# Attention stage: a ring of four row-score banks, three single column-score banks, one exponential per head

**Trace summary.** One profiled execution on the slowest core, in us unless ns is written; L12 is line 12 of the kernel. 1 busy time (PEld: TensorE's weight loads), 2 busy tenths in 40 slices (PEclk: granted clock), 3 DMA queues, 4 the chain that ended last, 5 costly groups with the idle time before them and its releaser, 6 DMA issues. The chain is left out here.

```text
span 3151.8 us, 62365 instructions
## 1 busy us (share of the span) xinstructions
PE 3018.4 (96%) x15602; PEld 2389.3 (76%) x15603; DVE 2064.9 (66%) x3863; ACT 1580.5 (50%) x2084; POOL 864.8 (27%) x774
## 2 busy tenths in 40 slices
PE   8999999999899999999999969988999999999998
PEld 6755555555688899999999954436888999999997
DVE  5466666663677566666666658997775566666665
ACT  3244444444411466566665648744124556566664
POOL 0011110000011333333333323442113344433333
PEclk9999999999999999999999989998999999999999
DMA  6421122220311577767777550024016777777674
GB/s 202 129 58 42 42 51 54 56 71 1 128 41 53 144 178 178 169 166 176 180 181 173 118 151 14 27 67 141 31 49 172 180 180 180 173 180 175 170 178 78
DMA packets 140045, 373.49 MB, mean 119 GB/s; under 512 B 21920, under 2 KB 24736, under 8 KB 136352
## 3 DMA queue, kind: packets, MB, share of 16 engines
q1 hardware_dynamic: 87776, 245.58, 25.0%
q0 software_dynamic: 52160, 126.61, 21.4%
HBM read 274.84 MB, written 97.29 MB: 118 GB/s over the span
## 5 line engine op out<-in xcount | busy, mean ns | idle before, releaser
L2010 DVE TENSOR_TENSOR first_lo<-first_raw,first_hi x228 | 553.1, 2426 | 104.1 <-ACT first_hi L1948 104.1
L1948 ACT ACTIVATE first_hi<-first_raw x228 | 461.4, 2024 | 29.8 <-DMA first_raw<-in_expert_weights_dram 12.0
L740 ACT ACTIVATE b_probs<-b_p_cols 128x1024 f32<-128x1024 f32 (+1 forms) x320 | 269.2, 893 | 286.7 <-PE b_p_cols L860 285.6
L2003 DVE TENSOR_TENSOR g_hidden<-g_gate,g_p_up 128x352 f32<-128x352 f32 x230 | 119.9, 521 | 444.1 <-PE g_p_up L2077 444.1
L1959 ACT ACTIVATE g_y<-g_p_y,first_rows_in 128x512 f32<-128x512 f32 x230 | 158.1, 688 | 339.6 <-PE g_p_y L2093 339.6
L2075 PE MATMUL g_p_gate<-first_hi,first_rows_hi 128*128 (+1 forms) x920 | 316.7, 344 | 4.4 <-DVEq L2026 4.4
L1895 POOL DMA_INDIRECT mixed_rows<-g_y,first_ids_out x118 | 187.1, 1585 | 454.4 <-ACT g_y L1959 292.2
L773 DVE TENSOR_REDUCE b_part_max<-b_p_ring 128x1 f32<-128x512 f32 x362 | 232.5, 686 | 117.9 <-PE b_p_ring L845 116.1
L2076 PE MATMUL g_p_gate<-first_lo,first_rows_hi 128*128 (+1 forms) x920 | 298.6, 325 | 0.0
L1895 POOL DMA_INDIRECT out_dram<-g_y,first_ids_out x112 | 181.7, 1622 | 424.7 <-ACT g_y L1959 301.4
L2077 PE MATMUL g_p_gate<-first_hi,first_rows_lo 128*128 (+1 forms) x920 | 297.4, 323 | 0.0
(11 more groups left out here) (386 smaller groups left out, 6462.1 us busy)
## 6 DMA issues: line engine op xcount, KB each, us to landing
first_raw<-in_expert_weights_dram SPq DMA_DIRECT2D x248, 544.0 KB, 8.0
qk_hi<-a_hi SPq DMA_DIRECT2D x32, 256.0 KB, 2.6
qk_lo<-a_lo SPq DMA_DIRECT2D x32, 256.0 KB, 3.0
xn_rows<-f_xn SPq DMA_DIRECT2D x8, 1024.0 KB, 8.2
b_q_stack<-qk_hi SPq DMA_DIRECT2D x28, 256.0 KB
b_k_stack<-qk_hi SPq DMA_DIRECT2D x28, 256.0 KB
first_raw<-in_expert_weights_dram SPq DMA_DIRECT2D x2, 2176.0 KB, 8.6
resid<-in_x_dram SPq DMA_DIRECT2D x4, 1024.0 KB, 12.2
```

The costliest lines, as they stand in the source:

```text
L740: act.activation(probs[:, q, :, 0:w], p_cols[:, m % NCOL, :, 0:w], ACT.Exp, scale=SCALE).then_inc(probs_ready, 1)
L1948: act.activation(hi[:, bass.ds(place, PIECE)], raw[:, bass.ds(source, PIECE)], ACT.Copy).then_inc(split_hi_ready, 1)
L2010: v.tensor_tensor(lo[:, bass.ds(place, PIECE)], raw[:, bass.ds(source, PIECE)], hi[:, bass.ds(place, PIECE)].bitcast(F32), ALU.subtract).t ...
```

**Old kernel.**

| what | value |
|---|---|
| time, median of 3 runs | 3155.61 us (3148.34 to 3158.35) |
| profiled execution | 3153.54 us, span 3151.8 us |
| granted TensorE clock, mean of the span | 0.984 |
| granted TensorE clock, 172 to 749 us | 1.00 |
| 172 to 749 us (577.00 us): TensorE matmul busy | 569.48 us |
| the same: VectorE busy | 372.54 us |
| the same: ScalarE busy | 288.85 us |
| the same: GpSimd busy | 62.33 us |

**Reference program.**

```python
def _L0_attn_a_ref(x, w_project, w_out):
    qkv = jnp.einsum('bsd,od->bso', x, w_project).reshape(b, s, 3, 16, 32)
    q, k, v = jnp.transpose(qkv, (2, 0, 3, 1, 4))
    att = jnp.einsum('bhqd,bhkd->bhqk', q, k) / math.sqrt(32)
    att = jnp.where(causal[None, None, :, :], -1e9, att)   # causal: above the diagonal
    att = jax.nn.softmax(att, axis=-1)
    out = jnp.einsum('bhqk,bhkd->bhqd', att, v)
    out = jnp.transpose(out, (0, 2, 1, 3)).reshape(b, s, d)
    return jnp.einsum('bsd,od->bso', out, w_out)
x = x + _L0_attn_a_ref(_layernorm(x), w_project, w_out)
```

**Modification.** The eight banks are dealt out anew: four to the ring, three to the column scores as single banks used in turn by the heads, and one to `p_out`. The exponential, with its semaphore, is one per head instead of one per step. The matmul of each head waits for the exponential three heads back. Within a group of two steps the order is rows m, columns m, rows m+1, columns m+1, then the shift, the out and the products.

```diff
--- before.py
+++ after.py
@@ -549,24 +549,25 @@
     NSTEP = len(steps)
     DIAGONAL = [m for m, (j, kt) in enumerate(steps) if kt >= j * BT]
     assert len(row_steps) == NSTEP and last_step == LAST_STEP
-    NPROB, NCOL, NRING = 4, 2, 3
-    LAG = 2
-    assert NSTEP % NPROB == 0 and NSTEP % NCOL == 0
+    GROUP = 2
+    NPROB, NCOL, NRING = 2 * GROUP, 3, 4
+    NUNIT = NSTEP * HPAIR
+    LAG = GROUP
+    assert NSTEP % NPROB == 0
 
     max_at = {(last_step[j] - LEAD) % NSTEP: (j, j < 2) for j in range(NB)}
     shift_at = {m + 1: jn for m, jn in max_at.items()}
     copy_at = {(last_step[j] + LAG) % NSTEP: (j, j == NB - 1) for j in range(NB)}
-    turn_at = {m + 2: jp for m, jp in copy_at.items()}
+    turn_at = {m + GROUP: jp for m, jp in copy_at.items()}
     assert max(shift_at) + 1 < NSTEP and max(turn_at) + 1 < NSTEP
-    assert all(m % 2 == 0 for m in shift_at) and all(m % 2 == 1 for m in turn_at)
+    assert all(m % GROUP == GROUP - 2 for m in shift_at) and all(m % GROUP == GROUP - 1 for m in turn_at)
+    assert all(m % GROUP == GROUP - 1 for m in last_step)
     pair_order = []
-    for m in range(0, NSTEP, 2):
-        pair_order += [("row", m, h) for h in range(HPAIR)]
-        if m in shift_at:
-            pair_order.append(("shift", m, shift_at[m][0]))
-        pair_order += [("row", m + 1, h) for h in range(HPAIR)]
-        if m + 1 in turn_at:
-            pair_order.append(("out", m + 1, turn_at[m + 1][0]))
+    for first in range(0, NSTEP, GROUP):
+        of_group = range(first, first + GROUP)
+        pair_order += [("row", m, h) for m in of_group for h in range(HPAIR)]
+        pair_order += [("shift", m, shift_at[m][0]) for m in of_group if m in shift_at]
+        pair_order += [("out", m, turn_at[m][0]) for m in of_group if m in turn_at]
     pair_order.append(("out", NSTEP, NB - 1))
     pair_at = {(kind, m, x if kind == "row" else 0): at for at, (kind, m, x) in enumerate(pair_order)}
     STRIDE = -(-(len(pair_order) - 1) // NRING) * NRING
@@ -584,7 +585,7 @@
         recip = sb("b_recip", [P, BT, HPAIR, 1])
         assert nc.sbuf_base <= pair0.v_pair_at
         p_ring = s.enter_context(nc.psum_tensor("b_p_ring", [P, NRING, BW], F32))
-        p_cols = s.enter_context(nc.psum_tensor("b_p_cols", [P, NCOL, HPAIR, BW], F32))
+        p_cols = s.enter_context(nc.psum_tensor("b_p_cols", [P, NCOL, BW], F32))
         p_out = s.enter_context(nc.psum_tensor("b_p_out", [P, BW], F32))
 
         blank = k.sem("b_blank")
@@ -650,7 +651,7 @@
 
                 def pair(n, i, next_loads):
                     for m in DIAGONAL:
-                        pool.wait_ge(probs_ready, n * NSTEP + m + 1)
+                        pool.wait_ge(probs_ready, n * NUNIT + (m + 1) * HPAIR)
                         pool.sem_inc(mask_order, 1)
                         pool.affine_select(out=probs[:, m % NPROB, :, 0:P], in_=probs[:, m % NPROB, :, 0:P], compare_op=ALU.is_ge, fill=0.0,
                                            base=0, pattern=[[0, HPAIR], [1, P]], channel_multiplier=-1).then_inc(masked, 1)
@@ -735,9 +736,11 @@
                 def pair(n, i, next_loads):
                     for m in range(NSTEP):
                         q, w = m % NPROB, width(m)
-                        act.wait_ge(cols_ready, n * NSTEP + m + 1)
                         act.wait_ge(probs_free, n * NSTEP + m + 1)
-                        act.activation(probs[:, q, :, 0:w], p_cols[:, m % NCOL, :, 0:w], ACT.Exp, scale=SCALE).then_inc(probs_ready, 1)
+                        for h in range(HPAIR):
+                            u = m * HPAIR + h
+                            act.wait_ge(cols_ready, n * NUNIT + u + 1)
+                            act.activation(probs[:, q, h, 0:w], p_cols[:, u % NCOL, 0:w], ACT.Exp, scale=SCALE).then_inc(probs_ready, 1)
                         if m in copy_at:
                             j, behind = copy_at[m]
                             if not behind:
@@ -854,12 +857,15 @@
                     d = max(kt - j * BT, 0) * P
                     if kt == 0:
                         pe.wait_ge(shift_loaded, (n * NB + j + 1) * SHIFTED)
-                    if not (is_first(n) and m < NCOL):
-                        pe.wait_ge(probs_ready, n * NSTEP + m - NCOL + 1)
                     for h in range(HPAIR):
-                        mm = pe.matmul(p_cols[:, m % NCOL, h, 0:BW - d], k_stack[i][h][0:NROW, kt * P:(kt + 1) * P],
-                                       q_stack[i][h][0:NROW, j * BW + d:(j + 1) * BW], start=True, stop=True)
-                    mm.then_inc(cols_ready, 1)
+                        u = m * HPAIR + h
+                        if u >= NCOL:
+                            pe.wait_ge(probs_ready, n * NUNIT + u - NCOL + 1)
+                        elif not is_first(n):
+                            same = max(e for e in range(NUNIT) if e % NCOL == u)
+                            pe.wait_ge(probs_ready, n * NUNIT - NUNIT + same + 1)
+                        pe.matmul(p_cols[:, u % NCOL, 0:BW - d], k_stack[i][h][0:NROW, kt * P:(kt + 1) * P],
+                                       q_stack[i][h][0:NROW, j * BW + d:(j + 1) * BW], start=True, stop=True).then_inc(cols_ready, 1)
 
                 def products(n, i, m):
                     j, kt = steps[m]
@@ -871,7 +877,7 @@
                     if m in DIAGONAL:
                         pe.wait_ge(masked, n * len(DIAGONAL) + DIAGONAL.index(m) + 1)
                     else:
-                        pe.wait_ge(probs_ready, n * NSTEP + m + 1)
+                        pe.wait_ge(probs_ready, n * NUNIT + (m + 1) * HPAIR)
                     for h in range(HPAIR):
                         mm = pe.matmul(p_out[h * HV:(h + 1) * HV, d:BW], v_pair[i][:, kt, h, :], probs[:, m % NPROB, h, 0:BW - d],
                                        start=(kt == 0), stop=(m in last_step))
@@ -899,24 +905,25 @@
                             wait_ring(n, "row", m, h)
                             rows_unit(n + 1 if ahead else n, 1 - i if ahead else i, (m + LEAD) % NSTEP, h, bank("row", m, h))
 
-                    for m in range(0, NSTEP, 2):
-                        rows_ahead(m)
-                        scores(n, i, m)
-                        scores(n, i, m + 1)
-                        if m in shift_at and not skipped(n, "shift", m):
-                            j, ahead = shift_at[m]
-                            wait_ring(n, "shift", m)
-                            turn_shift(n + 1 if ahead else n, j, bank("shift", m))
-                        rows_ahead(m + 1)
-                        if m + 1 in turn_at and not skipped(n, "out", m + 1):
-                            j, behind = turn_at[m + 1]
-                            wait_ring(n, "out", m + 1)
-                            turn_out(n - 1 if behind else n, j, bank("out", m + 1))
-                        for before in (m - LAG, m - LAG + 1):
-                            if before >= 0:
-                                products(n, i, before)
+                    for first in range(0, NSTEP, GROUP):
+                        of_group = range(first, first + GROUP)
+                        for m in of_group:
+                            rows_ahead(m)
+                            scores(n, i, m)
+                        for m in of_group:
+                            if m in shift_at and not skipped(n, "shift", m):
+                                wait_ring(n, "shift", m)
+                                turn_shift(n + 1 if shift_at[m][1] else n, shift_at[m][0], bank("shift", m))
+                        for m in of_group:
+                            if m in turn_at and not skipped(n, "out", m):
+                                j, behind = turn_at[m]
+                                wait_ring(n, "out", m)
+                                turn_out(n - 1 if behind else n, j, bank("out", m))
+                        for m in of_group:
+                            if m - LAG >= 0:
+                                products(n, i, m - LAG)
                             elif not is_first(n):
-                                products(n - 1, 1 - i, NSTEP + before)
+                                products(n - 1, 1 - i, NSTEP + m - LAG)
 
                 all_pairs(pe, pair)
                 for m in range(NSTEP - LAG, NSTEP):
```

**After the run.** New time over old: 1.0054, so slower.

| | before | changed kernel |
|---|---|---|
| median | 3153.90 us (5 runs, 3148.34 to 3158.35) | 3171.83 us (5 runs, 3168.58 to 3179.11) |
| ratio to before | | 1.0054, 95% interval 1.0035 to 1.0072 |
| profiled execution, span | 3153.54 us, 3151.8 us | 3171.83 us, 3170.1 us |
| first to last column matmul | 172.0 to 748.3 us | 171.1 to 766.6 us |
| after the last column matmul | 2403.5 us | 2403.4 us |

The change made the kernel slower by about 18 us. All of it lies in the attention stage, which went from 576.3 to 595.6 us; what follows takes the same time in both. In this document "pairs" are the stage's eight pairs of heads, counted from 0, and a "group" is two steps, four column matmuls; a pair has 20 groups.

The account below looks back on a forecast made before the run. TensorE was taken to bound the attention stage; about 29 us of new waits less 12 us from the ring made 17 us slower, shaded to 12: 3167 us, with a range of 3143 to 3183.

Parts of the forecast that it names:

- TensorE bounds the stage, the rest is hidden: Attention stage: matmuls busy 569.48 of 577 us, so stalls move the end by as much; ScalarE's 2.4 for 2.04 us is hidden.
- The new wait in the last pair: Last pair of heads: 11 groups without row matmuls in between lose about 0.4 us more each, 4 us.
- The new wait in the other groups: Fourth head's weight load waits about 0.2 us in some 16 of a pair's 20 groups, near 25 us for eight pairs.
- The ring: Weight loads' waits for VectorE's reductions, 36.4 and 23.8 us, mostly behind running matmuls; removing them gives back 10 to 14 us.
- the way in which the ring would be worth 40 us and the new wait 0.1 us a group: Strongest opposite case: ring 0.25 us a group, new wait 16 us in all, time about 3132 us; chance of faster 0.2.
- The change moves waits: In the stage, the amount of matmul work stays the same and only waits are removed or added.
- a shading: Sum of 17 us lowered to 12, since part of the new stall may overlap the weight loads of the products.

**Why the prediction was right, and where its steps missed.**

The forecast was 3167 us, slower by 12; measured were 3171.8 and slower by 17.9 (ratio 1.0054, interval 1.0035 to 1.0072). The main cause of the slowdown is the one it named: with three column banks a matmul waits for an exponential that is not done. Where nothing offsets it, in the last pair of heads, that cost 6.4 us; with its cost in the other pairs, less what the fourth ring bank and the new order gave back, it makes about 12.5 of the 19.3 us by which the attention stage grew. The other 6.8 us are a cause that the forecast didn't see, the length of TensorE's code.

**"TensorE bounds the stage, the rest is hidden": held.** The stage grew by 19.3 us and what follows it by nothing (2403.5 and 2403.4 us). ScalarE's longer time was hidden: with exponentials per head but four column banks, a full group of the last pair took 2.99 us, as before the change.

**The new wait in the last pair: right.** With three single banks for column scores, the fourth matmul of a group needs the bank of the first and waits for its exponential. Where no row matmuls stand in between, in the last 11 groups of the last pair, that cost 0.52 to 0.60 us a group in ten and 0.16 in one, and the last pair went from 61.3 to 67.7 us. Forecast for that pair were 0.2 us in most groups and 0.4 more in these 11, 7.6 us in all. It is shown from three sides: a fourth column bank brings the pair to 62.6 us, an exponential cut from 601 to 277 ns takes 0.33 us off a group, and the changed banks in the old order, with the row matmuls no longer in between, spread the wait to every group (81.5 us a pair instead of 74.3).

**The new wait in the other groups: mis-sized.** The forecast took 0.2 us in 16 of a pair's 20 groups, 3.2 us a pair. The waits came as foretold, some 17 a pair of 0.18 to 0.31 us at weight loads, 3.9 us together. But with the exponentials cut short all of them went, and a pair became only 1.4 to 1.6 us shorter. A wait of a weight load is not a delay of its size.

**The first pair: not foreseen.** It grew by 3.0 us. The load of ScalarE's exponential table, 1.28 us, used to start before the first column matmul and now starts 0.48 us behind it, so with three column banks the fourth column matmul stood idle for 1.15 us, and the clock was at 1.2 GHz for 3.4 us afterwards. With four column banks the load was as late, but nothing waited for it and the clock stayed up. The diff swapped ScalarE's two waits, and by the trace the one that stands ahead of the load is now that for the column matmul. The swap alone wasn't run; every run with the new ScalarE code has the load 0.48 us behind the matmul, and every run with the old code has it 0.81 us ahead.

**The ring: mis-sized too, and the new order had no term.** The forecast took back 10 to 14 us in all for the ring. Ring and order together, with the exponentials cut short so that they aren't waited for, give 0.9 us a pair (73.6 to 72.7), or about 6 in the seven pairs with row matmuls throughout. The two parts are larger and of opposite sign. The kernel before with the new order alone, on a ring of three, took 76.1 us a pair, 2.5 more, about 17 in seven pairs; my reading is that the second rows come sooner. From there to 72.7 the fourth bank gives about 3.4 a pair, by estimate 24 in seven. The forecast also named the way in which the ring would be worth 40 us and the new wait 0.1 us a group: the wait was near that (1.4 to 1.6 us in 20 groups), the ring worth over half of it, and the order took most of that away again. The forecast weighed the ring's waits by the 2.7 us for which matmuls had stood idle. That is a poor measure: with the order alone the stage grew by 19.8 us, while matmuls waited for VectorE in front of row scores for only 7.8 us in all, against 5.5 before. The Trainium skill, "Trainium Kernel Development and Optimization", section Performance Expectations, says of matmul busy time, whose complement this idle time is, that it "is a bad metric for how close a kernel is to roofline, because matmuls are pipelined". The trace agrees so far as it goes: 2.3 us more of this idle time stand beside 19.8 us more of time.

**"The change moves waits": incomplete.** This is the step that failed: the code had no term in the sum. A wait per head also made TensorE's loop body longer, from 1203 to 1365 instructions as the kernel writes them (about 1665 and 1745 recorded a pass). At each of the loop's two jumps back TensorE then idled for about 2 us, and the granted clock fell to 1.2 GHz for 6.8 us after one and 3.4 us after the other. The four pairs around the jumps took 303.8 us with the changed kernel's code and 297.0 with 1229 instructions, so by the stage's own times 6.8 of the 19.3 us are code. The kernel before with waits that never wait (1363 instructions) shows the same gaps and is 12 us slower than without them. The code queue moved 50 packets wherever the body had 1203 or 1229 instructions, none of them at a jump, and 68 wherever it had 1363 or 1365; the 18 further ones lie between the first jump, or a few us ahead of it, and the end of the loop. The Trainium skill, "Runtime: NRT & Kernel Launch", section Instruction fetch mechanics, says that code comes in blocks of 16 KiB, and that a taken branch whose target isn't in the current window of two blocks has to fetch it before execution goes on. The trace agrees on the blocks (1.11 MB in 68 packets are 16 KB each) and on the fetch at the jump. It doesn't bear out the window of two: the changed kernel's loop takes nine blocks a pass, and the kernel before, with a body only a little shorter, jumped back twice without a packet. What stays open is the whole time: with 1229 instructions it was 3170.6 us, not measurably less than 3171.8. In its profiled execution the 6.8 us saved at the jumps were met by 6.1 more in pairs 0 and 1, from a clock that stayed low longer in pair 0 and a late load of the maxima in pair 1.

The sum over the stage, in us: last pair +6.4, code +6.8, pair 0 +3.0, new wait less the gain of ring and order in pairs 1 to 6 about +3; together 19. The forecast had 7.6 for the last pair, 22 for the other groups' waits, less 12 for the ring, nothing for code, and 5 off as a shading: it came near by luck in its parts, because a wait taken too large made up for the missing terms, code and the first pair.

**What to carry to other kernels.**

When buffers are dealt out anew, count for every user how much work stands between a buffer's first writing and the next, in the stretch where that work is thinnest, and set it against the reader's latency: here 0.43 us to its start and 0.60 us of work, against two other matmuls in between in the last pair and four in the others. In a hardware loop, count the instructions of the engine that bounds it as well: a wait that is always met by then takes no waiting time and still lengthens the body. Waits that are implied by others can be left out, and here that took the gaps away, though the whole time didn't fall measurably. Look, too, at what the first use in a stage carries with it: two swapped waits put a table load of 1.28 us between the first column matmul and its exponential.

**What the runs showed of the hardware.**

- A loop body of 1363 or 1365 written instructions on TensorE (1743 to 1745 recorded) cost 1.9 to 3.5 us of idle time at each jump back, and one of 1229 (1685) none; the kernel that got there by waits that never wait lost 12 us in all.
- The longer bodies fetched 18 more code packets of 16 KB, nine for each pass after the first; the shorter ones fetched none at either jump.
- After such a gap the granted clock was at 1.2 GHz for 3.4 to 13.7 us (13.7 with the changed banks in the old order) although TensorE was busy again; two weight loads took 0.76 us in place of 0.42.
- A single head's exponential of 512 columns took 0.60 us and one of 128 columns 0.28, while one of 1024 columns in two banks took 1.02: the split costs about 0.18 us per step on ScalarE, and with four column banks it was hidden.
- The load of the exponential's table took 1.28 us and started 0.81 us before the first column matmul with the old ScalarE code, 0.48 us behind it with the new.
